# Clearing the matrix of counts from SyncE's queue instead of ScalarE's, in a graph network kernel

**Profiler page.** One profiled execution on the slowest core, in us unless ns is written; L12 is line 12 of the kernel. 1 busy time (PEld: TensorE's weight loads), 2 busy tenths in 40 slices (PEclk: granted clock), 3 DMA queues, 4 the chain that ended last, 5 costly groups with the idle time before them and its releaser, 6 DMA issues. The chain is left out here.

```text
span 4049.4 us, 39098 instructions
## 1 busy us (share of the span) xinstructions
PE 2540.4 (63%) x11802; PEld 1955.3 (48%) x11802; DVE 2397.9 (59%) x5102; ACT 1128.9 (28%) x1967; POOL 1878.6 (46%) x1269
## 2 busy tenths in 40 slices
PE   0627877333323333246666699970899999983899
PEld 0514444222222222223343489540788898882688
DVE  3438999656655565566666654330456555554788
ACT  0406665111111111110000043330343444433576
POOL 0004573878787787877777676777000000004100
PEclk5768888666665666567856699985899999976999
DMA  9393121445444444454444567211654555513155
GB/s 362 119 372 76 19 20 24 137 130 134 131 132 131 134 135 131 130 119 104 103 96 103 132 159 179 37 1 0 182 176 135 175 164 158 172 42 97 51 175 177
DMA packets 335672, 511.80 MB, mean 126 GB/s; under 512 B 144275, under 2 KB 225996, under 8 KB 328812
## 3 DMA queue, kind: packets, MB, share of 16 engines
q1 hardware_dynamic: 153276, 370.56, 28.8%
q0 software_dynamic: 134768, 58.46, 12.5%
q10 hardware_dynamic: 47424, 80.29, 5.4%
HBM read 363.74 MB, written 145.43 MB: 126 GB/s over the span
## 5 line engine op out<-in xcount | busy, mean ns | idle before, releaser
L1035 PE MATMUL ps<-rows_r,lhs_r 128*128 128x448 f32 x3500 | 896.8, 371 | 153.5 <-DVE ring_r L488 113.3
L667 POOL DMA_INDIRECT counts<-wts x391 | 693.1, 1773 | 582.4 <-DVE wts L1408 401.6
L676 POOL DMA_INDIRECT weights<-wts x391 | 656.1, 1678 | 264.9 <-issue 259.1
L1035 PEld LDWEIGHTS ps<-rows_r,lhs_r 128*128 128x128 f32 x3500 | 665.3, 190 | 223.2 <-issue 142.1
L488 DVE SCALAR_TENSOR_TENSOR ring_r<-ring,dinv,rows_r 128x896 fp32r<-128x896 f32 (+1 forms) x300 | 303.2, 1033 | 421.7 <-ACT rows_r L476 421.6
L684 POOL DMA_INDIRECT reg<-tab_p,w x416 | 460.2, 1106 | 175.2 <-issue 120.1
L1035 PE MATMUL ps<-ring_r,lhs_r 128*128 128x448 f32 x1750 | 524.5, 370 | 0.0
L1144 PE MATMUL ps<-reg 128*128 128x256 f32 x832 | 350.5, 577 | 186.9 <-DVE reg L1530 180.6
L1078 PE MATMUL ps<-cw,same 128*128 128x4 bf16 x1568 | 49.6, 166 | 620.6 <-DVE same L1393 620.6
L476 ACT ACTIVATE rows_r<-ring,dinv 128x896 fp32r<-128x896 f32 (+1 forms) x300 | 284.9, 951 | 495.7 <-PE ps L1035 348.4
L1450 DVE TENSOR_TENSOR reg<-ps,reg 128x512 f32<-128x512 f32 x208 | 143.5, 690 | 437.2 <-PE ps L1121 166.4
(11 more groups left out here) (239 smaller groups left out, 3363.8 us busy)
## 6 DMA issues: line engine op xcount, KB each, us to landing
ring<-weights SPq DMA_DIRECT2D x225, 448.0 KB, 3.3
ring<-counts SPq DMA_DIRECT2D x150, 448.0 KB, 3.3
zbuf<-reg SPq DMA_DIRECT2D x208, 256.0 KB, 2.5
reg<-zbuf SPq DMA_DIRECT2D x52, 1024.0 KB, 4.6
counts<-ring ACTq DMA_DIRECT2D x25, 1568.0 KB, 15.9
weights<-ring ACTq DMA_DIRECT2D x25, 1568.0 KB, 15.9
ring<-cells SPq DMA_DIRECT2D x56, 448.0 KB, 4.0
ring<-weights SPq DMA_DIRECT2D x75, 224.0 KB, 3.2
```

The lines of the kernel that those rows point to most:

```text
L667: pool.indirect_dma_start(counts, bass.IndirectOffsetOnAxis(ap=ix_c[:, k:k + 1], axis=0), vals_c[:, k:k + 1], None, compute_op=ALU.add).th ...
L676: pool.indirect_dma_start(weights, bass.IndirectOffsetOnAxis(ap=ix_w[:, k:k + 1], axis=0), vals_w[:, k:k + 1], None, compute_op=ALU.add).t ...
L1035: m = pe.matmul(bank[:, 0:BLK], lhs[part], rows[:, c:c + BLK], start=first, stop=last)
```

**Timings so far.**

| | before |
|---|---|
| time, median of 3 | 4051.16 us (4047.5 to 4053.88) |
| profiled execution, its own time | 4051.13 us |
| its span in the trace | 4049.4 us |
| PE / DVE / ACT / POOL busy | 63% / 59% / 28% / 46% of the span |
| q1 (SyncE's transfers) | 153276 packets, 370.56 MB |
| q10 (ScalarE's transfers) | 47424 packets, 80.29 MB |
| clears of counts, from issue to landing | 15.9 us median |

**Reference program.**

```python
edge_index = jnp.stack([src, dst])
h = jnp.maximum(_layernorm(x, axis=-1), 0.0)
x = x + _L0_gnn_ref(h, edge_index, edge_rep, ...)      # messages through W1, batch norm, two segment sums
h = jnp.maximum(_layernorm(x, axis=-1), 0.0)
x = x + _L1_gnn_ref(h, edge_index, edge_weight, ...)   # three propagations over the weighted graph
h = jnp.maximum(_layernorm(x, axis=-1), 0.0)
x = x + _L2_gnn_ref(h, edge_index, ...)                # attention
h = jnp.maximum(_layernorm(x, axis=-1), 0.0)
x = x + _L3_gnn_ref(h, edge_index, ...)                # sigmoid attention, segment sum

# in _L0_gnn_ref
messages = jnp.concatenate([node_rep[src], edge_rep[dst]], axis=-1)
messages = _bn_relu(messages @ W1, g1, b1)
edge_new = jax.ops.segment_sum(messages, dst, num_segments=edge_rep.shape[0])
aggregate = jax.ops.segment_sum(edge_new[dst], src, num_segments=node_rep.shape[0])
```

**Patch.** The 25 clears of `counts` and the one for its spare cells leave ScalarE's program and are issued by SyncE. There they stand behind the loads of x, edge_rep and epsilon and the store of the last rows of `tab_p`, and ahead of the two stores of `cells`. Their number, sizes, source and semaphore stay, and so does the wait for x that stood ahead of them. The clears of `weights` stay with ScalarE.

```diff
             sp.wait_ge(memset_done, 2)
             sp.dma_start(tab_p[N:NP], zeros[0:NP - N, 0:H]).then_inc(tables_stored, 16)
+            sp.wait_ge(x_loaded, 48)
+            clear = zeros.unsqueeze(1).to_broadcast([P, NB, BLK])
+            for t in range(NT):
+                sp.dma_start(counts_rows[t * P:(t + 1) * P].rearrange("r (a b) -> r a b", a=NB), clear).then_inc(zeroed_c, 16)
+            sp.dma_start(counts[SPARE:SPARE + NG * P].rearrange("(a p) o -> p (a o)", p=P), zeros[:, 0:NG]).then_inc(zeroed_c, 16)
             sp.wait_ge(cells_ready_cp, 1)
             sp.dma_start(cells[0:3 * P].rearrange("(b p) e -> p b e", p=P), cell_cp[:, 0:3, :]).then_inc(cells_stored, 16)
             sp.dma_start(cells[3 * P:NCH], cell_cp[0:NCH - 3 * P, 3, :]).then_inc(cells_stored, 16)
...
             act.wait_ge(memset_done, 2)
             act.wait_ge(x_loaded, 48)
             wide = zeros.unsqueeze(1).to_broadcast([P, NB, BLK])
-            for t in range(NT):
-                act.dma_start(counts_rows[t * P:(t + 1) * P].rearrange("r (a b) -> r a b", a=NB), wide).then_inc(zeroed_c, 16)
-            act.dma_start(counts[SPARE:SPARE + NG * P].rearrange("(a p) o -> p (a o)", p=P), zeros[:, 0:NG]).then_inc(zeroed_c, 16)
```

**Predicted.** It took the transfers themselves to bound the kernel where the change acts. ScalarE starting at about 142 instead of 127.1 us adds 15 us, passed on unchanged: 4051 + 15 = 4066 us, 8 times in 10 between 4057 and 4076 us.

**Effect.** The edit cost 0.53% of the run time.

The changed kernel takes 4070.98 us (median of five, 4066.81 to 4073.81), the kernel before 4047.73 us on the same chip (4046.74 to 4053.88). The medians differ by 23.3 us. The ratio of the runs is 1.0053, with an interval of 1.0038 to 1.0068: slower by 15 to 28 us.

A forecast was written before the change was run, and what follows sets the result against it.

The forecast's parts named there:

- the wait for cells, not the issuing, would decide: ScalarE's first square root waits for the stores of cells, now behind 40 MB of clears: start about 142 instead of 127.1 us.
- The terms of the sum: SyncE's queue: clears begin at 22 to 25 us, are issued by 132 us, cells land at 140 to 145 us; plus 15 us.
- the first term: Clears on SyncE: begin at 22 to 25 us, after edge_rep's load, and at the old pace of 109 us issued by 132 us.
- The other term: Landing on SyncE's queue: the spare clear lands 12 us after its issue ended, the cells just behind it, at 140 to 145 us.
- nothing behind would take it back: Stage copies, clears of weights, sort and GpSimd's adds follow one another, so all moves by the same 15 us.
- The rival: Stores of cells not waiting for clears: ScalarE starts at about 48 us, about 80 us go, to 3971 us; faster: 0.04.

**Why the prediction was right.**

The prediction was slower by 15 us, to 4066 us, in a range of 4057 to 4076 us. Measured were 4070.98 us, a median 23.3 us above that of the kernel before, and a loss of 15 to 28 us by the interval.

**The main cause.** The change takes 109 us of issuing from ScalarE, and ScalarE gains nothing, because its first square root waits for the stores of `cells` and these now stand behind the clears in SyncE's program. ScalarE waits for that transfer until 143.8 us; before, its own issuing ended at 127.1 us. With the two stores put ahead of the clears and nothing else changed, ScalarE began at 37.2 us, and the kernel took 3996.5 us, 0.9847 of the kernel before (0.983 to 0.9863) instead of 1.0053. With the clears left on ScalarE and only the two stores put behind them there, the kernel became slower as well, 1.0025 (1.0015 to 1.0035); its first square root came 11.2 us late, 7.1 of them in the wait for the cells and 4.2 in issuing them. So the cause is the order of the queue, shown both ways, and not the engine that issues the clears.

**That the wait for cells, not the issuing, would decide: right.** The profile of the kernel before shows no such wait, since the second store of cells was issued at 31.6 us and ScalarE came to the wait at 127 us. It had to be seen in the program: a wait that costs nothing now, for a transfer that the change moves.

**The terms of the sum: the sum came out, two terms did not.** The clears were said to begin at 22 to 25 us, to be issued by 132 us at the old pace of 109 us, and the cells to land about 12 us after that. They began at 25.1 us and were issued by 126.9 us. That is no later than in the kernel before (127.0 us), although they began 7.3 us later: the first term missed that a late start costs the clears nothing here. Before, they were issued beside the 3 MB load of edge_rep, whose issue took 15.1 us; now the load stands ahead of them, its issue took 9.1 us, and the 26 clears took 101.8 us instead of 109.3. The other term missed the issue of the two stores of cells. It took 5.8 us, where it had taken 1.1 us, and they landed 11.0 us after that: 16.9 us after the clears were issued, not 12. The errors cancel, 5 us each way, which was luck. The 142 us given for ScalarE's start also lies below the prediction's own terms, 132 + 12 = 144; measured were 143.8. The sum by the traces is 7.3 (later start) - 5.5 - 1.9 (faster issue) + 5.8 + 11.0 = 16.7 us, against 15 predicted, which is what the square root shows, 128.4 to 145.1 us.

**That nothing behind would take it back: right.** GpSimd's first add moves by 16.9 us and the last add of `weights` by 15.7 us. In two more kernels too the shift of the first add reaches the end, as far as the spread of the times can tell: with the stores of cells ahead of the clears the first add came 61.4 us earlier and the kernel took 62 us less, and with the stores behind ScalarE's own clears 11.2 us later and 10 us more. One reading under this step was loose: GpSimd is 7 or 8 tenths busy from some 700 us on, but the digits from 300 to 700 us are 4, 5, 7 and 3, since it waits for VectorE and TensorE there. The shift passes through these waits as well.

The change explains 16.9 us. What the medians show beyond that, some 6 us, no trace puts anywhere. The stretch from GpSimd's first add to its last took between 2508 and 2516 us in the traces of five kernels that differ only in these first transfers, and the stretch behind it between 1216 and 1221 us; the five executions of one kernel lay up to 7 us apart, before and after.

**The rival, a gain of some 80 us if the cells did not wait: its condition was not met, and its size was off.** When the stores of cells were put ahead of the clears, the gain was 62 us. ScalarE started even earlier than that rival had it, at 37.2 us and not at 48, and reached the clears of `weights` 89.4 us earlier than before the change, but with those of `counts` still under way. It had 140.3 us to spend on issuing them instead of 112.3, so 28 us of the gain went back. From 26 to 252 us all 16 DMA engines were busy and moved 368 GB/s on average, so two matrices of 40 MB and a table of 3 MB filled the stretch, whoever issued them. The rival took the earlier start as the gain and left this sharing out. The stretch was not at its best throughout, either: from 150 to 170 us only 249 GB/s were moved, while the small clear of the spare cells, a load of cells and a store of the table were under way; which of them costs this was not tried.

The Trainium skill (DMA: Bandwidth & Descriptors, Issuing engines are not separate DMA queues) says that transfers of all issuing engines run on the same 16 DMA engines and interleave. By that, the trace agrees: the clears of the two queues slowed each other, 140.3 us against 112.3. The same section of the Trainium skill calls the time to issue a transfer usually small beside the transfer. Here the issue of one clear takes 4.2 us, a quarter of the 15.9 us from issue to landing, and 25 in a row held ScalarE for 103.1 us; the measurement decides.

**What to carry to other kernels.**

Before a transfer is moved to another queue, list what stands behind it there and who waits for that, also the waits that cost nothing in the profile: 40 MB ahead of a store of 0.2 MB turned a gain of some 60 us into a loss of 17 us at GpSimd's first add. Small stores that another engine waits for belong ahead of bulk clears; here two statements moved up by a few lines were worth 2% of the time (1.0053 to 0.9847 of the kernel before). Issuing the 26 clears held an engine for 102 to 112 us while one set had the transfers to itself or nearly so, and for 140 us while two sets shared them, so the gain from freeing the engine shrinks where the next bulk transfers begin.

**What the runs showed of the hardware.**

- A clear of 896 single cells of 4 bytes, 3.5 KB in all, delayed the two stores behind it by 8.1 us, which shows when only this clear is moved behind them. That is as much as the issue of two clears of 1568 KB (3.9 us each). With it ahead, the DMA engines were busy for 0.84 of the time from 134 to 138 us and moved 48 GB/s; with it behind, 0.12 and 4 GB/s. The clear itself landed at 143.2 and at 141.5 us, 20.5 and 12.9 us after its issue began, so it is slow in either place and holds up what stands behind it. The Trainium skill (DMA: Bandwidth & Descriptors, Why small descriptors are slow (HBM only)) names fixed costs for every packet and descriptor. By that, the trace agrees in direction, and the price here is 8.1 us for 896 cells.
- How long an issue takes depends on what is under way: the first store of cells (192 KB) took 0.38 and 0.39 us to issue with only loads and a store of 75 KB ahead of it on its queue, and 4.18 to 4.45 us behind the clears. The load of edge_rep took 12.66 and 15.05 us beside ScalarE's clears, and 9.13 to 9.46 us without them.
- ScalarE's table load (the load of its function tables ahead of the first square root, 1.28 us) ran ahead of the wait for the cells where ScalarE had issued the clears and the stores itself: it started at 131.30 us, and 7.07 us of waiting followed it. In the changed kernel, where ScalarE had issued nothing, it started only when the wait ended, at 143.81 us, and so lay on the path; with the small clear moved it did the same, at 135.66 us. Why it is placed so was not tried.
